# Per-head copies of batch 1's K stacks, loads placed between them, and a reordered start of the V product in a transformer block on eight cores

## The diff under test

Four things change together. The K rows of batch 1 are copied one head at a time, three copies each (high, high, low), all on SyncE's queue, as soon as TS of that head of batch 0 is done; the scores wait for them in pairs of heads. The loads of `cproj`, MLP blocks 1 and 2 and `mod4` stand at heads 9, 13, 14 and 19 instead of 13, 13, 13 and 15, and in that order. Before the first transposes TensorE does 18 products of the identity with itself, and 6 after them, which nobody reads. At the start, V's tiles 0 and 1 are both multiplied with the high weights first and with the low ones afterwards, one half of the weights ahead of tile 2's transposes and one behind, and the second half's split stands behind the second LayerNorm chain and two normalisations.

The diff, cut:

```diff
...
     s += [("load_ctx0", t) for t in range(EARLY_TILES + 1, CT)]
     load("mod0", "x", "mod1", "q", "sk", "sv", "k", "mod2", "xt", "ctx1", "mod3", "proj", "qc")
 
+    s.append(("prewarm", 18))
     s += [("ctx_st", 0, t) for t in range(EARLY_TILES)] + [("ctx_chain", 0)] + [("ctx_norm", 0, t) for t in range(EARLY_TILES)]
     s.append(("ctx_st", 0, EARLY_TILES))
-    s += [("T", 0, t) for t in range(EARLY_TILES)]
+    s += [("T", 0, t) for t in range(EARLY_TILES)] + [("prewarm", 6)]
     high("v")
-    s += [("ctx_st", 0, EARLY_TILES + 1)]
-    split("v")
-    s += [("ctx_st", 0, t) for t in range(EARLY_TILES + 2, CT)] + [("ctx_chain", 1)]
-    s += [("ctx_norm", 0, t) for t in (2, 3)]
+    s += [("ctx_st", 0, t) for t in range(EARLY_TILES + 1, CT)] + [("split", "v", 0)]
+    s += [("Vhigh", 0, t) for t in range(EARLY_TILES)] + [("Vlow", 0, t, 0) for t in range(EARLY_TILES)]
+    s += [("ctx_chain", 1)] + [("ctx_norm", 0, t) for t in (2, 3)] + [("split", "v", 1), ("T", 0, 2), ("T", 0, 3), ("mod", 0)]
+    for t in range(EARLY_TILES):
+        s += [("Vlow", 0, t, 1), ("V", 0, t)]
+    s += [("ctx_norm", 0, 4), ("ctx_norm", 0, 5)]
     v = [values(0, t) for t in range(CT)]
-    s += v[0] + v[1][:2] + [("T", 0, 2)] + v[1][2:] + [("ctx_norm", 0, 4), ("T", 0, 3), ("mod", 0), ("ctx_norm", 0, 5)]
     s += v[2][:1] + [("T", 0, 4)] + v[2][1:] + [("modturn", 0), ("mod", 1)] + v[3][:1] + [("T", 0, 5), ("x_ln",)] + v[3][1:]
     s += [("modturn", 1)] + v[4] + [("xturn", 0), ("xturn", 1)] + v[5]
     s += [("qk", 0), ("qk", 1), ("qk", 2), ("qk", 3), ("sv", 0), ("sv", 1), ("mod", 2), ("modturn", 2)]
...
     s += keys(1, 0, 1) + keys(1, 1, 0) + values(1, 3)
 
     filler = (keys(1, 1, 1) + [x for f in (2, 3) for half in range(2) for x in keys(1, f, half)] + values(1, 4) + values(1, 5))
-    stacks = {HPF * f + HPF - 1: ("kstack", 1, f) for f in range(FC)}
-    loads = {13: [1, "cproj", 2], 15: ["mod4"], 21: [3, 4, 5, 6, "mod5"]}
+    loads = {9: ["cproj"], 13: [1], 14: [2], 19: ["mod4"], 21: [3, 4, 5, 6, "mod5"]}
     highs = {2: (0, 0), 4: (0, 1), 16: (1, 0), 17: (1, 1), 18: (2, 0), 19: (2, 1)}
     later = {21: [("cproj0", 0)], 22: [("cproj0", 1)], 23: [("cproj0", 2)], 24: [("cproj0", 3), ("x2add", 0)],
              25: [("x2turn", 0), ("x2_st", 0), ("warm", 1)], 26: [("mod", 4), ("x2_rs", 0, 0), ("x2_rs", 0, 1)],
...
             if filler and filler[0][0] in "KV":
                 s.append(filler.pop(0))
         s += later.get(h, [])
-        if h in stacks:
-            s.append(stacks[h])
+        if 0 <= h < NH:
+            s.append(("khead", h))
         for n in loads.get(h, []):
             s.append(("load", n))
         if h in highs:
...
                 sp.dma_start(w(n, "raw")[:], dram["w_mlp"][n]).then_inc(landed[n], 16)
             else:
                 if n == "cproj":
-                    sp.wait_ge(sm["k_mm"], 4 * FC)
-                    sp.wait_ge(k_landed[1][0], K_DMAS[1])
-                    sp.wait_ge(k_landed[1][1], K_DMAS[1])
-                    for f in range(2):
-                        sp.wait_ge(k_low_landed[f], 16 * HPF)
+                    for pair in range(HPF):
+                        sp.wait_ge(pair_landed[pair], 16 * K_PARTS * 2)
                 elif n == "mod4":
-                    sp.wait_ge(k_landed[1][2], K_DMAS[1])
-                    sp.wait_ge(k_landed[1][3], K_DMAS[1])
-                    for f in range(2, FC):
-                        sp.wait_ge(k_low_landed[f], 16 * HPF)
+                    for pair in range(HPF, NH // 2):
+                        sp.wait_ge(pair_landed[pair], 16 * K_PARTS * 2)
                 elif n == "mod5":
                     sp.wait_ge(sm["v_mm"], 2 * CT)
                     sp.wait_ge(sm["k_mm"], 4 * FC)
                 dst = mem[n + "_raw"] if n[:3] == "mod" else w(n, "raw")
                 sp.dma_start(dst[:], dram["w_chunks"][CHUNKS.index(n)]).then_inc(landed[n], 16)
 
-        def stack_k(bt, f):
-
-            if bt == 0:
-                sp.wait_ge(sm["mod_mm"], 4)
-            else:
-                sp.wait_ge(sm["ts_mm"], 2 * HPF * (f + 1))
-            hi, lo = k_parts(bt, f)
-            pieces = [(0, hi, "k_hi_done"), (2, hi, "k_hi_done")] + ([(1, lo, "k_lo_done")] if bt == 0 else [])
-            for i, part, done in pieces:
-                sp.wait_ge(sm[done], NTH[("K", bt, f, 1)])
+        def stack_early(f):
+
+            sp.wait_ge(sm["mod_mm"], 4)
+            hi, lo = k_parts(0, f)
+            for i, part, done in ((0, hi, "k_hi_done"), (2, hi, "k_hi_done"), (1, lo, "k_lo_done")):
+                sp.wait_ge(sm[done], NTH[("K", 0, f, 1)])
                 for r in range(HPF):
                     sp.dma_start(k_stack[i * HD:(i + 1) * HD, HPF * f + r, :].bitcast(F32),
-                                 part[r * HD:(r + 1) * HD, :].bitcast(F32)).then_inc(k_landed[bt][f], 16)
+                                 part[r * HD:(r + 1) * HD, :].bitcast(F32)).then_inc(k_landed[f], 16)
+
+        def stack_head(head):
+
+
+            sp.wait_ge(sm["ts_mm"], 2 * (head + 1))
+            f, r = divmod(head, HPF)
+            hi, lo = k_parts(1, f)
+            for i, part, done in ((0, hi, "k_hi_done"), (2, hi, "k_hi_done"), (1, lo, "k_lo_done")):
+                sp.wait_ge(sm[done], NTH[("K", 1, f, 1)])
+                sp.dma_start(k_stack[i * HD:(i + 1) * HD, head, :].bitcast(F32),
+                             part[r * HD:(r + 1) * HD, :].bitcast(F32)).then_inc(pair_landed[head // 2], 16)
 
         for step in PLAN:
             if step[0] == "load":
...
             elif step[0] == "load_ctx0":
                 load_ctx(0, step[1], ctx0_landed[step[1]])
             elif step[0] == "kstack":
-                stack_k(step[1], step[2])
+                stack_early(step[2])
+            elif step[0] == "khead":
+                stack_head(step[1])
             elif step[0] == "key_rows":
                 sp.wait_ge(sm["rows_set"], 1)
                 for f in range(1, FC):
...
                 for c in range(FC):
                     mm = pe.transpose(bank[:, at, c * P:c * P + n], c_raw[bt][0:n, t, c * P:(c + 1) * P], ident[0:n, 0:n])
                 mm.then_inc(sm["t_mm"], 1)
+            elif kind == "prewarm":
+                n, = arg
+                for _ in range(n):
+                    pe.matmul(bank[:, 5, 0:P], ident[:], ident[:], start=True, stop=True)
+            elif kind == "Vhigh":
+                bt, t = arg
+                at_t, n = TILES[t]
+                piece = ("V", bt, t)
+                out = bank[0:n, BANK_OF[piece], :]
+                freed(BEFORE[piece])
+                pe.wait_ge(sm["t_lo"], CT * bt + t + 1)
+                for k in range(FC):
+                    if t == 0 and k % 2 == 0:
+                        pe.wait_ge(sm["w_hi"], NTH_ROUND[("split", "v", k // 2)])
+                    pe.matmul(out, c_hi[:, k, at_t:at_t + n], w("v", "hi")[:, k, :], start=(k == 0), stop=False)
+                    pe.matmul(out, c_lo[:, k, at_t:at_t + n], w("v", "hi")[:, k, :], start=False, stop=False)
+            elif kind == "Vlow":
+                bt, t, half = arg
+                at_t, n = TILES[t]
+                out = bank[0:n, BANK_OF["V", bt, t], :]
+                weight_half_ready(pe, "v", half)
+                for k in range(half * FC // 2, (half + 1) * FC // 2):
+                    mm = pe.matmul(out, c_hi[:, k, at_t:at_t + n], w("v", "lo")[:, k, :], start=False, stop=(k == FC - 1))
+                if half == 1:
+                    mm.then_inc(sm["v_mm"], 1)
...
                     pe.wait_ge(sm["q_split"], FC)
                 if h >= 2:
                     pe.wait_ge(sm["neg_done"], h - 1)
-                if head % HPF == 0:
-                    pe.wait_ge(k_landed[bt][head // HPF], K_DMAS[bt])
-                    if bt == 1:
-                        pe.wait_ge(k_low_landed[head // HPF], 16 * HPF)
+                if bt == 1 and head % 2 == 0:
+                    pe.wait_ge(pair_landed[head // 2], 16 * K_PARTS * 2)
+                elif bt == 0 and head % HPF == 0:
+                    pe.wait_ge(k_landed[head // HPF], 16 * K_PARTS * HPF)
                 for half in range(2):
                     mm = pe.matmul(bank[0:N, M_BANKS[h % 2] + half, 0:HALF], q_stack[0:STACK, head % HPF, head // HPF, cols(bt)],
                                    k_stack[0:STACK, head, HALF_AT[half]:HALF_AT[half] + HALF], start=True, stop=True)
```

More of the change, by code:

```diff
@@ L37 @@
 STACK = 3 * HD
-K_DMAS = (16 * 3 * HPF, 16 * 2 * HPF)
-K_LOW_AT = {0: (0, 1), 1: (2,), 2: (3,)}
+K_PARTS = 3
 ROWS = STACK + 2 * HPF
@@ L209 @@
 NTH_ROUND = {s: i + 1 for i, s in enumerate(x for x in PLAN if x[0] == "split")}
-PIECES = [s for s in PLAN if s[0] in ("T", "K", "V", "mod", "modturn", "xturn", "aturn", "xback")]
-PIECE_BANKS = {"start": (0, 1, 6, 7), "self": (6, 7), "turn": (4, 6, 7), "norm": (5, 6, 7, 2, 3, 6),
+PIECES = [("V",) + s[1:] if s[0] == "Vhigh" else s for s in PLAN
```

(15 more changed lines are left out.)

## The program it belongs to

```python
# x: 16 x 100 x 512, context: 16 x 722 x 512, 16 heads of 32, MLP width 2048, all float32
shift_a, scale_a, gate_a, shift_m, scale_m, gate_m = split(silu(c) @ W_mod + b_mod, 6)
q, k, v = heads(modulate(_ln(x), shift_a, scale_a) @ W_qkv + b_qkv)
x = x + gate_a * (softmax(q @ k.T * scale) @ v @ W_proj + b_proj)
q_c = heads(_ln(x) @ W_qc + b_qc)                      # 100 queries
k_c, v_c = heads(_ln(context) @ W_kvc + b_kvc)         # 722 keys
x = x + softmax(q_c @ k_c.T * scale) @ v_c @ W_cproj + b_cproj
h = gelu(modulate(_ln(x), shift_m, scale_m) @ W_mlp1 + b_mlp1) @ W_mlp2 + b_mlp2
x = x + gate_m * h
```

## The kernel as it stood

| | |
|---|---|
| time, median of 3 runs | 262.87 us (261.65 to 295.13) |
| profiled execution | 261.86 us |
| its span, slowest core (5) | 260.1 us |
| spans of the eight cores | 256.0 to 260.1 us |
| TensorE matmul busy | 232.6 us, 89% |
| VectorE / ScalarE / GpSimd busy | 157.5 / 109.7 / 62.5 us |
| scores for the maxima (L747), idle before them | 5.6 us, for DMA k_stack<-k_lo_late |

### Profiler output for the unedited kernel

The page is one execution under the profiler, slowest core; times in us unless marked ns, Lnnn a source line. Parts: engine busy times, 40 slices in busy tenths (PEclk is TensorE's granted clock), DMA queues, the critical chain, the costliest instruction groups (busy, mean ns, idle before and its releaser), DMA issues.

```text
span 260.1 us, 5514 instructions; the slowest of 8 cores (256.0 to 260.1 us)
## 1 busy us (share of the span) xinstructions
PE 232.6 (89%) x2144; PEld 208.2 (80%) x2144; DVE 157.5 (61%) x375; ACT 109.7 (42%) x238; POOL 62.5 (24%) x63
## 2 busy tenths in 40 slices
PE   0499999999999999999889999199999889899992
PEld 0377777397999997899789999088999779799991
DVE  3685440284676537532968877136787477988745
ACT  2313242074335432232155554237344167488630
POOL 0120000094000000000033533117434208555600
PEclk9999999999999999999999999759999999999997
DMA  7999999800265556126005548932990698000001
GB/s 151 282 284 377 307 332 336 294 15 3 57 154 132 61 142 145 44 79 191 0 3 157 140 117 273 235 76 66 315 280 11 178 273 280 0 0 3 0 0 64
DMA packets 13775, 38.10 MB, mean 146 GB/s; under 512 B 2838, under 2 KB 5014, under 8 KB 12062
## 3 DMA queue, kind: packets, MB, share of 16 engines
q1 hardware_dynamic: 12550, 36.16, 47.9%
q10 hardware_dynamic: 1200, 1.59, 2.6%
HBM read 26.95 MB, written 0.41 MB: 105 GB/s over the span
## 4 chain that ended last, share of the span: by engine, by line
PE 77%; DVE 10%; DMA 8%; ACT 2%; issue 2%; SPq 1%; DVEq 0%; ACTq 0%
PE bank L287 11%; PE bank L772 7%; PE bank L603 5%; PE bank L872 4%; PE bank L294 4%; DMA c_raw<-in_ctx_dram 4%; PE bank L789 4%; PE bank L589 4%; DMA k_stack<-k_lo_late 4%; PE bank L604 4%; PE bank L747 4%; PE bank L605 4%; PE bank L590 4%; PE bank L591 4%; PE bank L703 2%; PE bank L618 2%
## 5 line engine op out<-in xcount | busy, mean ns | idle before, releaser
L1340 POOL TENSOR_TENSOR sums<-probs 128x300 f32<-128x300 f32 x32 | 27.4, 855 | 111.2 <-ACT probs L990 111.2
L1219 DVE TENSOR_REDUCE neg_top<-bank 100x1 f32<-100x724 f32 x32 | 28.7, 909 | 17.6 <-PE bank L747 17.5
L990 ACT ACTIVATE probs<-bank 128x300 f32<-128x300 f32 x64 | 23.5, 419 | 26.2 <-PE bank L772 24.6
L772 PEld LDWEIGHTS bank<-q_stack,k_stack 104*128 104x128 f32 x192 | 24.7, 189 | 0.6 <-issue 0.4
L772 PE MATMUL bank<-q_stack,k_stack 104*128 104x100 f32 x192 | 24.6, 265 | 0.0
L1321 POOL TENSOR_TENSOR mlp_lo<-mlp_raw,mlp_hi 128x512 fp32r<-128x512 f32 x16 | 21.6, 1372 | 10.4 <-ACT mlp_hi L894 10.4
L603 PE MATMUL bank<-c_hi,wk_hi 128*128 128x362 f32 (+1 forms) x64 | 23.0, 359 | 0.5 <-DVE k_lo L1136 0.4
L747 PE MATMUL bank<-k_stack,q_stack 96*100 96x362 f32 x64 | 16.4, 338 | 5.6 <-DMA k_stack<-k_lo_late 5.6
L604 PE MATMUL bank<-c_lo,wk_hi 128*128 128x362 f32 (+1 forms) x64 | 21.0, 329 | 0.0
L605 PE MATMUL bank<-c_hi,wk_lo 128*128 128x362 f32 (+1 forms) x64 | 20.9, 327 | 0.0
L872 PE MATMUL bank<-h_parts,mlp_hi 128*128 128x400 f32 x64 | 20.1, 368 | 0.1
(11 more groups left out here) (162 smaller groups left out, 508.9 us busy)
## 6 DMA issues: line engine op xcount, KB each, us to landing
mlp_raw<-in_w_mlp_dram SPq DMA_DIRECT2D x16, 512.0 KB, 10.0
mod_raw<-in_w_chunks_dram SPq DMA_DIRECT2D x6, 1024.0 KB, 14.6
k_stack<-k_hi SPq DMA_DIRECT2D x48, 90.2 KB, 2.2
c_raw<-in_ctx_dram SPq DMA_DIRECT2D x10, 256.0 KB, 5.0
k_stack<-k_lo SPq DMA_DIRECT2D x16, 90.2 KB, 2.1
k_stack<-k_hi_late SPq DMA_DIRECT2D x16, 90.2 KB, 4.6
wv_raw<-in_w_chunks_dram SPq DMA_DIRECT2D x2, 512.0 KB, 9.4
wq_raw<-in_w_chunks_dram SPq DMA_DIRECT2D x1, 1024.0 KB, 17.1
```

The costliest lines, as they stand in the source:

```text
L772: mm = pe.matmul(bank[0:n, TS_BANK + t // 3, (t % 3) * N:(t % 3 + 1) * N], k_stack[:, head, at_t:at_t + n], q_stack[:, head % HPF, head // ...
L1219: dve.tensor_reduce(neg_top[:, h:h + 1], bank[0:N, M_BANKS[h % 2]:M_BANKS[h % 2] + 2, 0:HALF], AX.XY, ALU.max, negate=True).then_inc(sm["n ...
```

## A guess before measuring

TensorE, busy 89% of the span, was taken to bound both changed stages, so only its idle or half-clock time could come back. 8.1 - 1.5 + 1.7 = 8.3 us off 262.9; predicted 254.3 us, range 250.5 to 258.8.

## Measured

The kernel now needs 0.61% more time.

| | before | after |
|---|---|---|
| time, median | 262.69 us (6 runs) | 263.85 us (6 runs, 263.09 to 264.31) |
| ratio | | 1.0061, 95% interval 1.0034 to 1.0089 |
| profiled execution | 261.86 us | 263.11 us |
| spans of the eight cores | 256.0 to 260.1 us | 250.5 to 252.4 us on five, 260.0 to 261.3 us on three |
| scores for the maxima, idle before them for k_stack | 5.6 us | none |

The kernel became 0.6% slower, and its cores fell into two groups. The ratio leaves out the executions in which the cores of one die ran slower than the other's, two of the six before (295.13 and 268.23 us) and three of the six after, so it differs from the quotient of the two medians. These are the cores of the profiled execution of the changed kernel, with each core's span and its mean granted TensorE clock.

A forecast was written before the change was run, and what follows sets the result against it.

The forecast's parts named there:

- The wait for the K stack goes, with the half clock behind it: Cross-attention head loop: idle before the scores and the half clock after it vanish, 5.6 + 2.5 = 8.1 us.
- 1.5 us come back from ScalarE's hold: Head loop: ScalarE may hold exponentials some 4 us for MLP block 1; TensorE's queued work covers most; 1.5 us subtracted.
- The strongest way to no gain: ScalarE waits for MLP block 1, about 4 us idle, TensorE at half clock again: 260 us; within 2% given 0.14.
- Block 1 is issued at 163.2: Head loop: MLP block 1's load, begun at 157.58 before, follows the cproj load and copies of heads 10 to 13: 163.2.
- The start gives 1.7 us: Kernel start: V's weight split moves behind the second LayerNorm chain, early identity products fill idle time; about 1.3 + 0.4 us.

## Looking back

### Why the prediction was wrong

The main cause of the measured outcome: ScalarE waited for the load of MLP block 1 ahead of its exponentials, TensorE stood 0.85 to 3.03 us for them, and on one to five of the eight cores of an execution its granted clock went to 0.50, for 13.7 to 17.1 us on the three cores of the profiled one. That costs such a core about 9 us, and one such core sets the time. With ScalarE's splits moved three heads later and nothing else changed, the kernel takes 253.84 us, 3.2% less than the kernel before timed beside it; the changed kernel took 263.85 us, 0.6% more than the kernel before.

Point by point:

- **The wait for the K stack goes, with the half clock behind it, for 8.1 us.** Right in mechanism, somewhat large. The changed kernel waits nowhere for the stack. With the start as before and the splits moved away, copies and loads alone brought 262.18 to 255.32 us, 6.9 us. The share of the half clock was read too small, from one window of 5 us: on the slowest core it lasted 6.7 us with TensorE at work, by an estimate 3.4 us lost and not 2.5. Why the whole gain was 6.9 us all the same, and not 9, was not followed further. The Trainium skill's page "DMA: Bandwidth & Descriptors", section "Issuing engines are not separate DMA queues", says that copies issued from SyncE and from ScalarE share the same 16 DMA engines. The trace of before agrees: the last copy on ScalarE's own queue was issued at 159.18, after three weight loads on SyncE's, and landed 9.48 us later, where the median of the eight such copies is 3.0 us.
- **1.5 us come back from ScalarE's hold, since TensorE's queued work covers most of some 4 us.** This is the step that failed. The hold was 1.41 to 3.59 us, no more than estimated. But TensorE's queued work covered only some 0.56 us of it on every core. And the stand was priced by its length alone, while the stand before it, which the same prediction had read, had been priced with the half clock behind it. Left out were, by an estimate from half the time at half clock, 6.8 to 8.5 us on each core that fell.
- **The strongest way to no gain: TensorE idle long enough to fall to half clock again, 260 us.** This is what happened, at 263.85 us, and it was taken for unlikely. It was said to need about 4 us of idle; on core 3 it took 2.22. It was also thought of as one event, where there are eight cores with different waits and the slowest sets the time.
- **Block 1 is issued at 163.2.** It was issued between 159.41 and 162.00, since the `cproj` load no longer waits for the last K product and goes out at 151.74 on core 3. The error was in the change's favour and did not save it.
- **The start gives 1.7 us.** In the kernel with the later splits, putting the start back cost 1.5 us. One part was misread: the early products were said to fill idle time, but 18 of them are 36 instructions, which run from 5.62 us and hold the first transposes until 12.08 on a core whose normalisation before them starts at 9.51; before, the transposes began 0.7 us after it. The other part came out: on the same core V's first products stand 0.23 us apart from 15.2 us on, where in the kernel before they stood 0.43 us apart until 18.5 us. What the early products are worth by themselves was not tried.

That the clock is the cause, and not the delayed exponentials, is shown by the kernel in which TensorE has 3.70 us of unread products to do in the hold: ScalarE was held up to 5.91 us, no core of the profiled execution fell, and the time was 257.25 us, 1.6% under the kernel before timed beside it. That a denser loop is not the cause is shown by the kernel with the later splits: 20.00 of 20 us busy on core 3, at 1.00. Of TensorE's clock the Trainium skill's page "TensorE: Matmul & The Clock Gate", section "Part 1: The HAM clock gate", says that it is binary, 1.2 or 2.4 GHz, and that the lower state is the default which activity lifts. By that rule a stand can cost more than its length, and the rows at 0.50 behind one agree. Why the low clock then lasts 13.7 to 17.1 us with TensorE recorded busy, where it was 3.4 to 10.2 us in the kernel before, stays open, and so does why it falls on some cores of an execution and not on others.

### What to carry to other kernels

When a wait is removed, look for what was waiting in its shadow: here the next weight split ran inside the old wait and cost nothing, until the old wait was gone. An instruction that waits for a DMA should not stand in an engine's stream ahead of work on which TensorE depends; here moving it three heads later was worth some 9.5 us, with each kernel taken against the kernel before as timed beside it. And price a stand of TensorE with the clock behind it, core by core: where the slowest of eight cores sets the time, a fall that strikes one core in eight is paid in full.

### What the runs showed of the hardware

- Stands of about 2 us were enough for half clock: 2.22, 2.96 and 3.03 us in the changed kernel, 2.04 and 1.49 us in the one with 28 added instructions. But 1.76 us in the changed kernel, and 1.72 us behind 3.70 us of unread products, were not followed by it. In the kernel with the earlier loads one core fell for 3.4 us at 199.8 us, behind two stands of 0.55 and 0.51 us. The length of a stand alone does not order these.
- The fallen clock stayed at 0.50 for 13.7 to 17.1 us while TensorE was recorded busy nearly all the time. Before, with stands of 2.78 to 5.57 us, it was up again after 3.4 to 10.2 us: the stands were longer and the falls shorter.
- The Trainium skill's page "TensorE: Matmul & The Clock Gate", in its note on the peak-current limiter, expects 1.95 GHz once three cores of a die run dense matmuls. In these kernels all eight cores work at once, and the granted clock reads 1.00: the means over whole spans of the kernel with the later splits are 0.997 and 0.998. Here the measurement decides.
- Adding 28 instructions to TensorE's stream brought a stand of up to 2.0 us some 20 us later, in the middle of 32 matmuls without a wait between them; 8 instructions with as much work did not. In the profiled execution, each of the six stands of 0.4 us or more ended 2.2 to 2.5 us after a transfer on the DMA queue that the profile's page calls `q8 instruction` had started (on core 4 the transfer lies between 187 and 188 us, the stand ends at 189.82). That fits a wait for instructions; no run varied their loading alone, so it is not shown.
